# Rests taken by TensorE in PSUM and causal cuts by GpSimd, in a chain of three attention layers

### What is the reference?

```python
# A
Q, K = (_rope(Q), _rope(K))
scores = jnp.einsum('bhqd,bhkd->bhqk', Q, K) / jnp.sqrt(jnp.asarray(D_KV, x.dtype))
scores = jnp.where(causal, scores, jnp.asarray(-jnp.inf, scores.dtype))
attn = jax.nn.softmax(scores, axis=-1)
out = jnp.einsum('bhqk,bhkd->bhqd', attn, V)
# B
c = jnp.cumsum(logf, axis=1).transpose(0, 2, 1)
scores = jnp.einsum('bihd,bjhd->bhij', q, k).astype(jnp.float32) * scale
scores = scores + c[:, :, :, None] - c[:, :, None, :]
# C
qkv = x @ W_qkv + b_qkv
scores = jnp.where(causal, scores, NEG)
# the chain
x = x + A(_layernorm(x)); x = x + ffn0(_layernorm(x))
x = x + B(_layernorm(x)); x = x + ffn0(_layernorm(x))
x = x + C(_layernorm(x)); x = x + ffn1(_layernorm(x))
x = x + scan(_layernorm(x)); x = x + ffn1(_layernorm(x))
```

### What was edited?

After a cast, TensorE subtracts the part from the float32 value that still stands in PSUM, by a bf16 matmul with minus the identity; all three parts are casts by ScalarE from PSUM. The jobs' steps are skewed against each other over four banks, and each job has its own staging buffer. The scratch in DRAM is laid out by halves of the tokens, and group 0 is loaded in two halves, the first as soon as the first two jobs are stored. The values' projections move from between the jobs to between the blocks of the first pass. In A and C the mask matmul of the loop goes; GpSimd sets the upper triangle of the 128 columns to zero after the exponential, six exponential buffers take the place of four, and the value matmuls lag by two steps. In B the masks stay, the query scale moves into the exponential, and the gates are divided by it.

```diff
+            late = 1 if rope else 0
+            for n in range(len(JOBS) + 2 + 2 * late):
+                PE_JOBS += [("qk", n), ("rot", n - 1), ("rest0", n - 1 - late), ("rest1", n - 2 - late)]
+                if rope:
+                    ACT_JOBS += [("mid", n - 3), ("low", n - 4), ("high", n - 2), ("copy", n)]
+                else:
+                    ACT_JOBS += [("high", n), ("mid", n - 1), ("low", n - 2)]
+            FIRST_C = len([b for b in PASS1 if b[0] == 0 and b[5] < 4])
+            rest = [("v", t) for t in range(TILES)]
+            FRONT = [rest.pop(0) for _ in range(3 if bias else 1)]
             for b in range(len(PASS1)):
-                ORDER.append(("max", b))
-                if b % 3 == 2 and rest:
-                    ORDER.append(rest.pop(0))
+                FRONT.append(("max", b))
+                if b % 2 == 1 and rest:
+                    FRONT.append(rest.pop(0))
...
             pt = [a.bitcast(BF16).rearrange("p (r n) -> p r n", r=3)
-                  for a in (stage_t[:, 0:768], stage_t[:, 768:1536], un[:].rearrange("p b n -> p (b n)"))]
+                  for a in (stage_t[:, 0:768], stage_t[:, 768:1536], un[:].rearrange("p b n -> p (b n)"),
+                            *(arena_q[:, 4096 + i * 768:4096 + (i + 1) * 768] for i in range(len(JOBS) - 3)))]
+            extra = xnT[:].rearrange("p k (a n) -> p k a n", a=2)
+            lag = 2 if sides == 1 else 1
+            ring = 2 * (lag + 1)
+            prob = lambda i: probs[:, i % ring] if i % ring < 4 else extra[:, i % ring - 4]
...
                 fill_rows()
-                for n in range(FIRST):
-                    store(n)
-                if gates:
-                    store_gates()
-                wait_stored(sp, FIRST)
-                load(0)
+                for c in range(CHUNKS):
+                    if c and gates:
+                        store_gates()
+                    for n in range(2 * c, 2 * c + 2):
+                        store(n)
+                    if c and gates:
+                        load_gates(0)
+                    sp.wait_ge(stored[c], 32)
+                    load_chunk(0, c, first_loaded[c])
...
+                for step in range(groups * len(PASS2)) if sides == 1 else ():
+                    c, j = PASS2[step % len(PASS2)]
+                    if j < 4 * c:
+                        continue
+                    for pair in range(2):
+                        i = 2 * step + pair
+                        pool.wait_ge(exp_done, i + 1)
+                        p = prob(i)[:, :, 0:P]
+                        pool.affine_select(p, p, [[0, 2], [1, P]], ALU.is_ge, 0.0, base=0, channel_multiplier=-1).then_inc(cut, 1)
...
+            def cast(act, n, part):
+                kw = {"bias": bqk[:, JOBS[n][0], JOBS[n][1]:JOBS[n][1] + 1]} if bias else {}
+                act.activation(pt[n][:, part], ps[:, job_bank(n), :], ACT.Identity if bias else ACT.Copy,
+                               **kw).then_inc((cast1, cast2, cast3)[part], 1)
...
-                    if b == 0:
-                        pe.wait_ge(loaded[s], 16 * n_load * (g // SLOTS + 1))
+                    if g == 0 and b in (0, pl.FIRST_C):
+                        pe.wait_ge(first_loaded[1 if b else 0], 16 * n_load)
+                    if i == 0 and rope:
                         pe.wait_ge(f_ready, len(JOBS))
+                    if i == pl.FIRST_C:
+                        pe.wait_ge(cast3, len(JOBS))
...
-                    mm = scores(0)
-                    if sides == 1 and j >= 4 * c:
-                        mask(0, 0)
+                    scores(0)
                     mm = scores(1)
-                    if j >= 4 * c:
+                    if sides > 1 and j >= 4 * c:
                         for r in range(sides):
-                            for a in ((1,) if sides == 1 else (0, 1)):
+                            for a in (0, 1):
                                 mm = mask(a, r)
...
                     pe.wait_ge(exp_done, 2 * step + 2)
+                    if sides == 1 and j >= 4 * c:
+                        pe.wait_ge(cut, cuts(step + 1))
...
+                def rest(n, part):
+                    pe.wait_ge((cast1, cast2)[part], n + 1)
+                    pe.matmul(ps[:, job_bank(n), :], minus_idb[:], pt[n][:, part], start=False, stop=True,
+                              skip_group_check=True).then_inc((rem1, rem2)[part], 1)
...
-                        prev = (g, k - 1) if k else (g - 1, len(PASS2) - 1)
+                        prev = (g, k - lag) if k >= lag else (g - 1, len(PASS2) + k - lag)
...
-                def first_rest(n):
-                    dve.wait_ge(cast1, n + 1)
-                    if n >= 2:
-                        dve.wait_ge(rem2, n - 1)
-                    dve.tensor_tensor(rem[:, n % 2], fsrc[:, n % 2], pt[n % 3][:, 0], ALU.subtract).then_inc(rem1, 1)
-
-                def last_rest(n):
-                    dve.wait_ge(cast2, n + 1)
-                    dve.tensor_tensor(pt[n % 3][:, 2], rem[:, n % 2], pt[n % 3][:, 1], ALU.subtract).then_inc(rem2, 1)
```

More of the change, by code:

```diff
@@ L947, in build, with plan @@
             pass
-        def plan(rows):
+        def plan(rows, rope, bias):
             per_tile = GH * rows // P
@@ L983, in plan @@
             FIRST = len(JOBS) // KD
[L984 to L993, removed]
@@ L1000, in plan, with p1_bank @@
             START = len(PASS1) + EARLY
-            p1_bank = lambda i: i % 6 if i < START else P1_RING[(i - START) % 3]
+            job_banks, early_banks = ((4, 5, 0, 1), (2, 3)) if rope else ((2, 3, 4, 5), (0, 1))
+            def p1_bank(i):
+                if i < FIRST_C:
+                    return early_banks[i % 2]
+                return (job_banks + early_banks)[(i - FIRST_C) % 6] if i < START else P1_RING[(i - START) % 3]
             def p1_before(i):
-                return max(i - 2, START) if i >= START else max(i - 5, 0)
+                if i >= START:
+                    return max(i - 2, START)
+                return max((j for j in range(max(0, i - 8), i) if p1_bank(j) == p1_bank(i)), default=-1) + 1
@@ L1036, in attention @@
             sem = lambda s: ph.sem(f"{name}_{s}")
[L1037 to L1044, removed]
+            p_ready, cast1, rem1, cast2, rem2, cast3, v_ready, v_kept, ones = (
+                sem(s) for s in ("p_ready", "cast1", "rem1", "cast2", "rem2", "cast3", "v_ready", "v_kept", "ones"))
+            if rope:
+                f_ready = sem("f_ready")
+                r_ready, cos_ready, roped, src_ready = (sem(s) for s in ("r_ready", "cos_ready", "rope", "src_ready"))
+            if gates:
+                z_ready, gact, gdve, summed, carried, gate_parts, gstored = (
+                    sem(s) for s in ("z_ready", "gact", "gdve", "summed", "carried", "gate_parts", "gstored"))
+                gates_in = [sem(f"gates_in{s}") for s in range(SLOTS)]
+            stored = [sem(f"stored{b}") for b in range(len(JOBS) // 2)]
+            first_loaded = [sem(f"first_loaded{c}") for c in range(CHUNKS)]
             loaded = [sem(f"loaded{s}") for s in range(SLOTS)]
@@ L1048, in attention @@
                 sem(s) for s in ("filled", "p1_ready", "p1_free", "mp_ready", "turned", "mT_ready"))
+            if sides == 1:
+                cut = sem("cut")
             p2_ready, exp_done, pv_done, u_ready, normed, chain, clean = (
@@ L1052, in attention @@
             n_load = sides * 2 * len(RUNS) if sides > 1 else NP + len(RUNS)
-            QK, ROT, V, ACC, MISC = 2, 4, 6, 6, 7
+            pieces = CHUNKS if sides > 1 else 1
+            QK, V, ACC, MISC = 2, 6, 6, 7
             two = lambda a: a.rearrange("p (b n) -> p b n", b=2)
             stage, stage_t = probs[:].rearrange("p a b n -> p (a b n)"), attn_tok[:].rearrange("p t n -> p (t n)")
[L1060 to L1063, removed]
+            f, fcos, fsin = (two(stage[:, i * 1024:(i + 1) * 1024]) for i in range(3))
             pt = [a.bitcast(BF16).rearrange("p (r n) -> p r n", r=3)
-                  for a in (stage_t[:, 0:768], stage_t[:, 768:1536], un[:].rearrange("p b n -> p (b n)"))]
+                  for a in (stage_t[:, 0:768], stage_t[:, 768:1536], un[:].rearrange("p b n -> p (b n)"),
[4 more added lines that the diff above has]
+            prob = lambda i: probs[:, i % ring] if i % ring < 4 else extra[:, i % ring - 4]
+            cuts = lambda steps: 2 * sum(1 for n in range(steps) if PASS2[n % len(PASS2)][1] >= 4 * PASS2[n % len(PASS2)][0])
             def wait_stored(eng, jobs):
-                for b in range(3):
-                    eng.wait_ge(stored[b], 16 * len(range(b, jobs, 3)))
+                for b in range(jobs // 2):
+                    eng.wait_ge(stored[b], 32)
             g_log, g_min, g_cum, g_rem = (stage[:, i * 256:(i + 1) * 256] for i in range(8, 12))
@@ L1080, in store, with load_chunk @@
                     sp.wait_ge(cast2, n + 1)
-                    sp.wait_ge(rem2, n + 1)
```

(172 more changed lines are left out.)

62 lines of the change are left out of this document (29 added, 33 removed).

### What does the profiler show before the change?

The page is one execution under the profiler, slowest core; times in us unless marked ns, Lnnn a source line. Parts: engine busy times, 40 slices in busy tenths (PEclk is TensorE's granted clock), DMA queues, the critical chain, the costliest instruction groups (busy, mean ns, idle before and its releaser), DMA issues. The chain is left out here.

```text
span 2104.2 us, 33609 instructions
## 1 busy us (share of the span) xinstructions
PE 1786.3 (85%) x12612; PEld 1001.2 (48%) x12612; DVE 1439.8 (68%) x3033; ACT 1047.0 (50%) x1826; POOL 159.0 (8%) x137
## 2 busy tenths in 40 slices
PE   7677998879998978997786799987999897898777
PEld 5533436634433753436462343653444375344646
DVE  5857845578884558838775884558888465883876
ACT  5332674426667432565353266442666743366534
POOL 0310000000000000014131000000000000001413
PEclk9877999979999997998987799997999999799888
DMA  7027201221000136000012710122110014500010
GB/s 220 15 67 119 31 2 43 51 85 38 25 13 2 43 84 99 2 2 1 6 45 72 119 15 2 43 65 78 34 33 3 2 43 100 83 2 2 1 28 24
DMA packets 52000, 91.62 MB, mean 44 GB/s; under 512 B 10484, under 2 KB 43940, under 8 KB 48004
## 3 DMA queue, kind: packets, MB, share of 16 engines
q1 hardware_dynamic: 51832, 89.42, 18.5%
HBM read 65.04 MB, written 23.56 MB: 42 GB/s over the span
## 5 line engine op out<-in xcount | busy, mean ns | idle before, releaser
L1471 DVE TENSOR_REDUCE mx<-ps 128x1 f32<-128x512 f32 (+4 forms) x1248 | 733.1, 644 | 114.4 <-PE ps L1241 84.6
L1449 ACT ACTIVATE probs<-ps 128x1024 f32<-128x1024 f32 (+3 forms) x768 | 583.5, 812 | 288.2 <-PE ps L1268 201.2
L1235 PE MATMUL ps<-arena_k,arena_q 61*128 61x512 bf16 (+7 forms) x1536 | 438.6, 357 | 60.8 <-DMA arena_k<-parts_scratch 26.8
L1262 PE MATMUL ps<-arena_q,arena_k 99*128 99x512 bf16 (+7 forms) x1536 | 363.1, 332 | 24.7 <-ACT probs L1449 10.2
L1295 PE MATMUL ps<-probs,v_aug 128*9 128x512 f32 (+7 forms) x3072 | 320.8, 490 | 0.7 <-ACT u_sb L1437 0.7
L1235 PEld LDWEIGHTS ps<-arena_k,arena_q 96*128 96x128 bf16 (+1 forms) x1536 | 129.3, 101 | 372.1 <-DVE mx L1471 257.0
L1241 PE MATMUL ps<-masks 64*128 64x128 bf16 (+5 forms) x1120 | 193.9, 243 | 0.0
L1262 PEld LDWEIGHTS ps<-arena_q,arena_k 99*128 99x128 bf16 (+1 forms) x1536 | 125.6, 96 | 138.8 <-ACT probs L1449 63.5
L1268 PE MATMUL ps<-masks 128*128 128x128 bf16 (+2 forms) x1536 | 191.5, 211 | 0.0
L673 ACT ACTIVATE sd<-var 128x1 f32<-128x1 f32 x144 | 29.2, 203 | 230.1 <-DVE var L626 230.1
L1268 PEld LDWEIGHTS ps<-masks 64*128 64x128 bf16 (+1 forms) x1536 | 115.8, 96 | 18.0 <-issue 1.2
(11 more groups left out here) (181 smaller groups left out, 2888.8 us busy)
## 6 DMA issues: line engine op xcount, KB each, us to landing
parts_scratch<-attn_tok SPq DMA_DIRECT2D x36, 384.0 KB, 2.9
arena_q<-parts_scratch SPq DMA_DIRECT2D x96, 128.0 KB, 7.6
wL_lo<-wlo_scratch SPq DMA_DIRECT2D x4, 2144.0 KB, 7.9
arena_k<-parts_scratch SPq DMA_DIRECT2D x16, 384.0 KB, 6.9
parts_scratch<-un SPq DMA_DIRECT2D x12, 384.0 KB, 3.9
arena_k<-parts_scratch SPq DMA_DIRECT2D x16, 256.0 KB, 8.8
wA<-in_wA SPq DMA_DIRECT2D x3, 1024.0 KB, 7.5
arena_q<-parts_scratch SPq DMA_DIRECT2D x32, 96.0 KB
```

The costliest lines, as they stand in the source:

```text
L1235: mm = pe.matmul(bank[:, h, :], aug_q[r0:r0 + rows1, s, slot + h, t * P:(t + 1) * P], aug_k[r0:r0 + rows1, s, slot + h, half * CHUNK:half ...
L1262: return pe.matmul(ps[:, bank + a, 0:N], aug_k[r0:r0 + rows2, s, slot, j * P:(j + 1) * P], aug_q[r0:r0 + rows2, s, slot, q0:q0 + N], start ...
L1449: act.activation(probs[:, i % 4, :, 0:N], ps[:, b:b + 2, 0:N], ACT.Exp, scale=scale).then_inc(exp_done, 1)
L1471: dve.tensor_reduce(mx[:, g % 2, half, t, h0:h0 + per], ps[:, bank, 0:per * n].rearrange("p (h n) -> p h n", h=per), AX, ALU.max).then_inc ...
```

### How fast was the old version?

| | |
|---|---|
| median of three runs | 2102.33 us (2102.27 to 2102.62) |
| the profiled execution | 2105.89 us, span 2104.2 us |
| TensorE matmuls busy | 1786.3 us (85%) |
| VectorE busy | 1439.8 us (68%) |
| ScalarE busy | 1047.0 us (50%) |
| GpSimd busy | 159.0 us (8%) |
| mean granted TensorE clock | 0.913 of full speed |

### Did it help?

The edit saved 3.0% of the run time.

The changed kernel takes 2041.86 us (median of 4, 2040.47 to 2043.38) beside 2102.47 us (median of 4) for the kernel before; the ratio is 0.970, interval 0.968 to 0.972: 60.6 us faster. The prediction said 2022, range 1990 to 2055.

The account below looks back on a forecast made before the run. TensorE was taken as the limit in the loop of A (busy 113.91 of 118.5 us), and a transfer as holding the fronts' first blocks. 2102 - 29 (masks) - 56 (fronts) = 2017, with 5 given back 2022 us, range 1990 to 2055.

Parts of the forecast that it names:

- the fronts give 7, 10 and 11 us in A, B and C, 56 in all: Six fronts over two batch rows: 7 us for A, 10 for B, 11 for C, 2 x 28 = 56 us.
- the split load lets the first blocks run while the second half lands: Fronts: the first eleven blocks run while the second half lands, roughly 6 us in A and C.
- In B the gate rows still hold the block back: Front of B: despite the split load, the gate rows still hold back the first score block; no size given.
- casting from PSUM, without VectorE's operations and the wait for one of three buffers, lets the stores start earlier in B and C: Fronts: two VectorE operations per job go, stores start earlier in B and C; in A deeper skew uses up most.
- the values moved behind the jobs cost little: Fronts: values moved out of the projection run behind VectorE's maxima and should cost little; no size given.
- 512 masks at 0.06 us go, 29 us: Loops of A and C: 32 masks in each of 16 groups, 0.06 us of issue each, about 29 us saved.
- 5 given back for loops not wholly bound by TensorE: Loops: 5 us added back to the 2017 us sum because a loop is not wholly bound by TensorE.
- a select takes 0.65 us, or 2.6 in the worst case: GpSimd in A and C: 0.65 us per select, 10 per group; at 2.6, about 2238 us in all; slower 0.05.
- the lag of two steps hides it: Loops of A and C: 10 us of selects per 30 us group stay hidden since value matmuls lag two steps.

### Why was the prediction right, and where its steps failed?

The main cause of the gain is that the first score block of each attention no longer waits for the whole of group 0: the six fronts, each from the first projection matmul to the loop, shrank from 407.6 to 357.7 us in sum, and with group 0 loaded whole again, all else as changed, they took 421.1 and the kernel 2099.13 us instead of 2041.86. Time and direction were forecast rightly (2022 us, range 1990 to 2055; measured 2041.86). The 20 us by which the forecast was too low are nearly the sum of three errors: 6 us too much for the fronts, 5 too much for the loops of A and C, and 8 us that the loops of B lost.

- That the fronts give 7, 10 and 11 us in A, B and C, 56 in all, was right but a little large; they gave 7.3, 8.0 and 9.7 on average, 49.9 in all. That the split lets the first blocks run while the second half lands held: in C the load of the first half was issued 15.2 us after the front's start, that of the whole group in the kernel before 18.1 us after it, and the wait of 8.13 us ahead of the first block is gone. In B the gate rows still hold the block back, as forecast, by 1.32 us.
- That casting from PSUM, without VectorE's operations and the wait for one of three buffers, lets the stores start earlier in B and C: this step failed. In B the first store was issued 9.7 us after the front's start instead of 7.7, in C 9.1 instead of 7.8; the fourth in C 15.5 us after it in the kernel before, and 15.5 with the new jobs and the whole load. With VectorE subtracting in PSUM instead of TensorE the fronts took 357.3 us instead of 357.7. What was forecast for this step came from the early half instead, so that the sizes for B and C came near is in part luck. The eight buffers matter because without them (three put back) the later jobs wait for stores queued behind the half loads, and the kernel took 2132.1 us. No run put the split alone into the kernel before, so what it would give with the old jobs is not shown.
- That the values moved behind the jobs cost little: the stretch from the first block to the turned maxima went from 27.4 to 26.3 us in A, 26.8 to 28.0 in B and 28.0 to 26.1 in C, so this held; it was not tried by itself.
- That 512 masks at 0.06 us go, 29 us, less 5 given back for loops not wholly bound by TensorE: the mechanism held, the 5 were too few. The loops of A and C shrank by 18.7 us, and putting the masks back cost 16.0 us of time. The work was sized rightly: in the loop of A TensorE's busy time fell from 115.26 to 107.95 us, 7.3 us and so a quarter of 29. But the loop won only 5.2 (118.06 to 112.89), as TensorE's idle time in it rose from 2.7 to 5.0 us; its wait for VectorE's maxima ahead of their turning, for one, went from 0.5 to 1.7. The four groups of that loop won 2.3, 1.3, 1.2 and 0.4 us; in the last no first pass runs beside it, and TensorE was busy 22.47 of 23.73 us even before.
- That a select takes 0.65 us, or 2.6 in the worst case: it took 0.41. That the lag of two steps hides it held, as no wait of TensorE for it stands in the trace; a lag of one step was not tried.
- Not foreseen: the two loops of B became 7.9 us longer, 4.4 of it in their first groups (in the first batch row 28.84 to 31.08 us). Both kernels enter the loop with TensorE at the lower of its two clocks, 1.2 GHz, after 4.00 us in which TensorE was busy 2.20. In the kernel before the clock rose within the first 8.6 us of the loop, in the changed kernel it did not; why, is not shown. These are the windows of those 8.6 us, before and then changed (third value from the end is the granted clock):

```profile
462.40:471.00 8.60, 8.58 (x99) 4.39 (x101) 6.26 (x11) 6.37 (x9) 0.00 (x0) 0.78 0.40 113
```

```profile
442.10:450.70 8.60, 8.58 (x69) 4.21 (x73) 4.89 (x9) 5.38 (x7) 0.00 (x0) 0.50 0.25 71
```

  TensorE is just as busy, but begins 69 matmuls instead of 99. The middle groups of B took 28.36 instead of 28.19 us, 2.3 us in all; the negated maxima are written in two operations there instead of one, and the loads of later groups are issued by halves, either of which would fit, but neither was tried alone. The last group of the first batch row took 23.06 instead of 21.88 us, at a granted clock of 0.93 instead of 1.00.

### What carries over to other kernels?

Where an engine is held by a transfer of everything while it could begin on a part, split the transfer first; the new work ahead of the transfer, with the values moved behind it, won nothing here without the split (421.1 us of fronts, 407.6 before). A split puts more issues into the queue, so look at what stands behind them: with three staging buffers the stores behind the half loads turned the gain of 61 us into a loss of 28. Work taken from an engine shortens a loop only as far as that engine stays the limit: here 7.3 us of TensorE's work in the loop of A gave 5.2 us.

### What did the hardware show that I had not expected?

A VectorE sum of two SBUF operands (128 x 512, result in PSUM) took 0.70 us alone and 1.40 us when GpSimd's product was running. In the front of A of the changed kernel, GpSimd in order of time and then VectorE:

```profile
146.81 1.27 POOL L1219 TENSOR_TENSOR probs<-probs,cs 128x512 f32<-128x512 f32 x1 [1.75 <-ACT probs L1251]
...
155.88 1.27 POOL L1219 TENSOR_TENSOR probs<-probs,cs 128x512 f32<-128x512 f32 x1 [1.76 <-ACT probs L1251]
```

```profile
146.52 0.69 DVE L1592 TENSOR_TENSOR probs<-ps,cs 128x512 f32<-128x512 f32 x1 [0.90 <-PE ps L1407]
147.24 1.40 DVE L1596 TENSOR_TENSOR ps<-probs 128x512 f32<-128x512 f32 x1
...
158.33 0.70 DVE L1596 TENSOR_TENSOR ps<-probs 128x512 f32<-128x512 f32 x1
```

GpSimd's product ends at 148.08, and the sum beside it ends 0.56 us later, at 148.64: it looks as if it had hardly begun before. The last sum, at 158.33, starts after GpSimd's last product and takes 0.70. The Trainium skill's page "SBUF — State Buffer", section "Who interferes with whom", says that a VectorE instruction with two SBUF inputs contends with a GpSimd instruction that reads SBUF, and that the later one blocks; the trace agrees. The products of VectorE beside it, with one operand in PSUM, kept their 0.69 us. With VectorE subtracting the rests the sum fell between two of GpSimd's products and took 0.70 us, and a job took 2.72 instead of 3.00 us; the fronts of A were no shorter for it (65.2 instead of 64.6 us).
